# A spectral convolution on one core: Gamma two units ahead instead of three, five places for the mix's copy and three for its input

### Which function is being tuned?

```python
xf   = fftshift(fft2(x, norm='ortho'))
mag  = abs(xf).mean(axis=1)                      # mean over channels
center = mag[:, h0:h0+7, w0:w0+7].reshape(B, 49)
hid  = relu(center @ w1 + b1)
kern = aniso_kernels(hid @ w2 + b2)              # B x 7 x 7, normalised
filt = conv 7x7, zero padded, of real and imaginary part, with kern per image
rr, ii = einsum("bchw,oc->bohw", filt.real, wr), einsum(..., filt.imag, wr)
out  = ifft2(ifftshift(rr + 1j * ii)).real + x
```

### Which lines change?

Gamma is added two units ahead of its chunk instead of three, so the first image has two such units before its first tile instead of three, and the last step for a chunk comes in the chunk's second unit. The ring of copies `zs` has five places instead of four, that of mix inputs `xc` three instead of four. In SyncE's order the mix input three tiles on now comes ahead of the residual tile, which is asked for twelve tiles on instead of thirteen; the fourth mix input is asked for among the second image's pieces.

```diff
-XS = 4
-ZS = 4
+XS = 3
+ZS = 5
 RS = 16
...
-GLAG = 3
+GLAG = 2
...
             for t in range(XS):
                 load_mix(t)
             for g in range(FG):
                 load_front(1, g)
+                if g == 4:
+                    load_mix(XS)
             for t in range(RS):
                 load_res(t)
             for t in range(TOTAL):
                 p, s = t // TILES, 2 * (t % TILES)
-                if RS <= t + 13 < TOTAL:
-                    load_res(t + 13)
-                if t + XS < TOTAL:
+                if 1 <= t and t + XS < TOTAL:
                     load_mix(t + XS)
+                if RS <= t + 12 < TOTAL:
+                    load_res(t + 12)
```

### What did one profiled run look like?

The page is one execution under the profiler, slowest core; times in us unless marked ns, Lnnn a source line. Parts: engine busy times, 40 slices in busy tenths (PEclk is TensorE's granted clock), DMA queues, the critical chain, the costliest instruction groups (busy, mean ns, idle before and its releaser), DMA issues.

```text
span 1777.1 us, 35891 instructions
## 1 busy us (share of the span) xinstructions
PE 1688.8 (95%) x14658; PEld 1223.9 (69%) x14658; DVE 1014.8 (57%) x2205; ACT 596.7 (34%) x1017; POOL 750.3 (42%) x516
## 2 busy tenths in 40 slices
PE   4787999999999999999999999999999999999995
PEld 1445777776777777677767777777677777777774
DVE  0044775557745587346764477545774568755552
ACT  1332333333333332333333333333333332232221
POOL 0002445444444444444444534444344444455555
PEclk8987999999999999999999999999999999999998
DMA  9982999888998998988989889988899767788763
GB/s 369 402 345 76 335 327 333 324 308 324 330 348 291 327 326 318 327 281 315 333 314 343 296 299 341 334 309 323 315 345 342 277 237 260 270 289 309 292 237 119
DMA packets 149580, 541.51 MB, mean 305 GB/s; under 512 B 17394, under 2 KB 17657, under 8 KB 149418
## 3 DMA queue, kind: packets, MB, share of 16 engines
q1 hardware_dynamic: 112554, 404.99, 64.7%
q0 software_dynamic: 36864, 134.23, 19.1%
HBM read 404.94 MB, written 134.22 MB: 303 GB/s over the span
## 4 chain that ended last, share of the span: by engine, by line
PE 85%; DMA 4%; POOL 3%; SPq 2%; DVE 2%; issue 2%; ACT 2%; DVEq 0%; POOLq 0%
PE ps L461 48%; PE ps L490 8%; PE ps L511 7%; PE ps L478 6%; PE ps L423 5%; POOL res L401 2%; PE ps L560 2%; DMA xn<-in_xn 2%; DMA out<-res 2%; PE ps L450 1%; SPq L351 1%; DVE zs L964 1%; PE ps L616 1%; PE ps L434 1%; PE ps L625 1%
## 5 line engine op out<-in xcount | busy, mean ns | idle before, releaser
L401 POOL TENSOR_TENSOR res<-res,zs 128x1024 f32<-128x1024 f32 x256 | 603.7, 2358 | 937.9 <-DVE zs L964 935.1
L461 PE MATMUL ps<-wrt_sb,xc 128*128 128x256 f32 x4096 | 979.2, 388 | 0.0
L461 PEld LDWEIGHTS ps<-wrt_sb,xc 128*128 128x128 f32 x4096 | 759.9, 192 | 171.1 <-issue 65.3
L977 DVE TENSOR_TENSOR res<-res,ps 128x512 f32<-128x512 f32 x512 | 317.4, 682 | 411.1 <-PE ps L511 354.6
L663 ACT ACTIVATE zs<-ps 128x512 f32<-128x512 f32 x512 | 305.6, 597 | 691.9 <-PE ps L461 691.9
L964 DVE SCALAR_TENSOR_TENSOR zs<-zs,wt,ps 128x256 f32<-128x256 f32 x1024 | 412.3, 475 | 215.0 <-PE ps L490 214.8
L404 POOL DMA_DIRECT2D out<-res x256 | 146.4, 572 | 80.8 <-POOL res L401 71.8
L490 PE MATMUL ps<-dsb,expand_sb 8*128 8x256 f32 x2048 | 147.6, 402 | 17.1 <-issue 15.5
L511 PEld LDWEIGHTS ps<-comb_sb,turned 32*128 32x128 f32 x4096 | 128.8, 190 | 47.2 <-issue 47.2
L511 PE MATMUL ps<-comb_sb,turned 32*128 32x128 f32 x4096 | 153.5, 287 | 4.4 <-DVE res L977 4.4
L663 ACT ACTIVATE dsb<-ps 128x512 f32<-128x512 f32 x144 | 86.0, 597 | 159.6 <-PE ps L478 103.3
(11 more groups left out here) (123 smaller groups left out, 674.6 us busy)
## 6 DMA issues: line engine op xcount, KB each, us to landing
xc<-in_xc SPq DMA_DIRECT2D x256, 512.0 KB, 5.3
res<-in_xm SPq DMA_DIRECT2D x256, 512.0 KB, 4.8
out<-res POOLq DMA_DIRECT2D x256, 512.0 KB, 5.5
xn<-in_xn SPq DMA_DIRECT2D x224, 512.0 KB, 7.0
res<-in_xn SPq DMA_DIRECT2D x32, 512.0 KB, 13.5
fold_sb<-in_fold SPq DMA_DIRECT2D x1, 448.0 KB
spread_m_sb<-in_spread_m SPq DMA_DIRECT2D x1, 448.0 KB
comb_sb<-in_comb SPq DMA_DIRECT2D x1, 256.0 KB
```

Source lines behind the costliest of these rows:

```text
L401: nc.gpsimd.tensor_tensor(v, v, zs[:, t % ZS, :, :], ALU.add).then_inc(r_add, 1)
L461: last = mm(ps[:, pair, C * i:C * (i + 1)], xc[:, t % XS, h, P * n:P * (n + 1)], wrt_sb[:, h, :], start=(h == 0), stop=(h == CH - 1))
L977: tt(rows, rows, ps[:, 2 + i, :].rearrange("p (n o) -> p n o", o=OG), ALU.add).then_inc(gam_add, 1)
```

### How long did it take before?

| | |
|---|---|
| time, median of 3 runs (lowest to highest) | 1781.66 us (1774.22 to 1783.69) |
| the profiled execution: its own time, its span | 1778.86 us, 1777.1 us |
| granted TensorE clock over the span | 0.973 |
| PE busy (matmuls) | 1688.8 us, 95% |
| DVE, ACT, POOL busy | 1014.8, 596.7, 750.3 us |
| DMA moved | 541.51 MB, mean 305 GB/s |

### What did the forecast say?

From about 180 us on TensorE was taken to bound the kernel, so only idle time could be won back: 1781.7 - 3.7 (start) - 10 (waits) = 1768 us, between 1755 and 1785.

### What happened to the run time?

The changed kernel takes 1752.12 us (median of four runs, 1751.55 to 1752.33); the kernel before took 1779.89 us over four runs.

The account below looks back on a forecast made before the run.

Parts of the forecast that it names:

- the way by which late tiles reach TensorE: VectorE waited 56.5 us for residual tiles before adding Gamma, as SyncE stood for stores; TensorE felt 15.5 us before delta's spreading.
- The term for the waits: Ahead of delta's spreading: Gamma one unit later needs residual tiles later, so 10 of TensorE's 15.5 us of waits go.
- The discount of a third: Ahead of delta's spreading: only 10 of 15.5 us go, estimated with the residual request waiting for a store one tile older.
- The term for the start: Before the first chunk: two Gamma units instead of three save a 4.8 us step; a 1.1 us transpose stays, about 3.7 us go.
- The way to slower: Pool begins chunks a unit later, stores delay SyncE's requests, TensorE waits for mix input: 1 us in 32 chunks, 1800 us; slower 0.13.
- Three inputs are enough: Mix-input ring, three in place of four: two tiles of 6.7 us give 13.3 us against 5.3 us to land.
- the fifth copy: Ring of copies: the fifth place covers Pool's wait for the later Gamma; no size given.

### Why was the prediction wrong in size, and what the time was made of?

Forecast were 1768 us, from 1755 to 1785, by two terms: 3.7 us in the chain at the start and 10 us of waits. Measured were 1752.12 us. The direction was right, and so was the way by which late tiles reach TensorE; the clock behind the waits was left out, and the size was not right.

**The main cause.** In the kernel before, the last residual tile of a new image's first chunk landed 2.9 to 6.1 us behind the Gamma that was to be added to it. VectorE stood, and TensorE, whose next spreading needed the same PSUM banks, waited 1.1 to 4.2 us in each of six images. After the change the tile lands 5.2 to 6.0 us ahead. From one spreading of delta to the next, those six steps are 13.7 us shorter, and two steps right behind them had lost another 4.8 us to the half clock: 18.5 of the 26.8 us between the two profiles. With half of each residual tile left out and Gamma still three units ahead, the waits nearly vanish as well (3.2 us in place of 15.5), and the ratio to the kernel before is 0.983 (0.978 to 0.988), no less a gain than the change's 0.986. With one tile an image asked for two tiles later in the changed kernel, at the same bytes moved, they return, 7.0 to 11.2 us each, and the kernel takes 1832 us, 1.023 (1.018 to 1.028) of the kernel before.

**The step that failed: the clock had no term.** The sum counted TensorE's idle time alone and took its busy time as fixed. The granted clock of 0.98 in 800 to 1000 us stood in the window that the forecast quoted, and was not priced. In the kernel before, the 6 us around a wait of 4.24 us were followed by 6 us at 0.50, so at 1.2 GHz. The Trainium skill, in "TensorE: Matmul & The Clock Gate", section "HAM oscillation — how this bites in real kernels", describes a kernel in which a wait for a transfer between bursts of matmuls, when it is long enough, lets the array fall back to half rate, so that the next burst begins slow. The trace agrees for this wait, with 0.50 behind the 4.24 us; of the other five waits, of 1.1 to 2.2 us, one alone, of 1.8 us, had a longer step behind it.

Low stretches make 12 of the 26.8 us: 4.8 us behind the waits, 5.0 us net in the steps with the filter's small tables, and 2.3 us in the start. Only the 4.8 us are shown to come with the waits: with the late tile put into the changed kernel the steps with waits were 56.9 us longer, and the steps behind them 21.3 us. The other 7.3 us no run ties to the change. The start ran at half rate in the kernel with the late tile, whose start is that of the changed kernel, and at full rate with Gamma three units ahead and half of each residual tile left out; for the small tables see below. By our estimate, 26.8 less 7.3, the two profiles would lie 19.5 us apart without them, which from 1779.89 us gives 1760 us, inside the forecast range. So that the time came out below the range is in part luck, as far as these runs show.

**The term for the waits was too small.** Forecast were 10 of 15.5 us; at the six image starts, which had 13 us of them, all went. TensorE's wait ahead of delta's spreading is 3.3 us after the change, and the waits for the next image's rows, left out of the sum, gave 1.4 us. The discount of a third had no ground in the trace: landings and Gamma's spreading, set side by side for each chunk, show a lateness of at most 6.1 us. The need comes a unit, some 13 us, later, and the request one tile, some 6.3 us, later. Measured, the tiles gained 8.9 to 11.9 us on the need. What is left of the waits lies in the seventh image: from its chain on the changed kernel is 3.0 us longer than the kernel before, for the most part by a wait of 1.55 us ahead of one spreading, at the end of 11 us in which VectorE was busy for 10.86 us, and by 1.7 us of half clock behind it. The forecast had no term for that.

**The term for the start had the right size for half the reason.** Forecast were 3.7 us, a step of 4.8 us less a transpose of 1.1 us. The stretch from the first of Gamma's transposes to the first spreading of delta fell from 27.2 to 22.8 us, by 4.3 us. Only 2.0 us of that are the missing step: the last of the steps ahead moved from 146.92 to 144.32 us, of which 0.6 us were gained before. What lay in the same gap was not just a transpose of 1.1 us, but also its wait of 1.7 us for ScalarE's copy. The other 2.3 us came behind it, where matmuls that ran at half rate before (eight of the mix of the boundary rows in 3.78 us) ran at full rate (1.99 us); as said, that came and went in other runs whatever the length of the chain. So of the forecast 3.7 us, 2.0 are shown.

**The way to slower was real, and the new order closes it.** The forecast feared that Pool, beginning each chunk a unit later, would hold back SyncE's ordered requests until TensorE waits for the mix's input. With Gamma's lag changed alone the kernel took 1839 us, on a chip where the kernel before took 1788 us, and TensorE waited 62.8 us, though for the next image's rows. With the mix's input first in the order, SyncE's time in front of stores fell from 1044.3 to 125.2 us. The order alone does not pay: with Gamma at three units, the other edits kept, the kernel took 1815 us on that chip, since the residual tiles were asked for later still.

**Three inputs are enough, and the fifth copy is not what counts.** TensorE has no wait for the mix's input in the profile after, as forecast from two tiles of 6.7 us against 5.3 us to land. With four copies and four inputs in the changed kernel the ratio was 0.990 (0.987 to 0.993): ScalarE waited 97.6 us for Pool, and TensorE felt 2.0 us of it at most, in five steps of the last two images.

**What stays open.** The steps with the small tables (twelve matmuls with 7 or 128 columns in 1.4 us) fell to half clock in four of the first six images before and in one after, with no idle time of TensorE above 0.25 us ahead of them. They do not go with the waits: with four copies and four inputs in the changed kernel, where the tiles land some 6 us ahead, it was four of six again, and with the late tile, where TensorE waited 7 to 8 us in each of these images, two of six. What decides is open, and 5.0 of the 26.8 us rest on it. All four runs of the changed kernel lie within 0.8 us, on one chip. Nor do the runs separate the two halves of the new order, the mix's input ahead of the residual tile and the residual tile asked for twelve tiles on in place of thirteen.

### What carries over to other kernels?

Where one in-order queue serves several rings, ask what each request waits for, and put the request that is paced by the bottleneck ahead of the one that waits for a store; here the later need of one ring and the earlier request of the other were two halves of one change, and each half alone was slower. To price a wait of TensorE, set the landing of the data beside the moment of its use, chunk by chunk, and add the low clock behind the wait: here 0.35 to 0.37 us for each microsecond of longer step, as a mean, for short waits often had none behind them.

### What did the runs show that was not expected?

The spread between runs of one kernel can go with the granted clock. The kernel before, with late tiles, had 1774 to 1784 us in four runs, the changed kernel 1751.55 to 1752.33 us. With the old rings put back, seven runs ran from 1751.92 us at a mean clock of 0.981 to 1765.64 us at 0.973; if the whole span were slowed by the missing 0.008, that would be 14 us, and 13.7 us were measured.
